# Root values in a PSUM bank, a three-operation Newton step, and layer 2 in quarters, in a four-layer attention kernel

### What is the reference?

```python
x = x + (x @ B[id0].T) @ A[id0].T                      # layer 0: low rank, one of 8 adapters per sequence
x = x + x @ weight[id1].T                              # layer 1: one of 16 full 512 x 512 weights per sequence
x = x + x @ W.T + 0.5 * (x @ lora_A[id2]) @ lora_B.T   # layer 2: shared weight, and a rank-32 part of one of 5 labelers
# layer 3: attention
q, k, v = x @ Wq.T, x @ Wk.T, x @ Wv.T                 # 32 query heads, 8 key and value heads, 128 values each
def _rmsnorm(t, w):
    var = jnp.mean(t * t, axis=-1, keepdims=True)
    return t * jax.lax.rsqrt(var + EPS) * w
q, k = _rope(_rmsnorm(q, q_norm_w), pos), _rope(_rmsnorm(k, k_norm_w), pos)
# scores against 512 cached keys in pages and 32 new ones, masked softmax, values
x = x + o @ Wo.T
```

### Which lines change?

Three things are changed.

First, VAR, NT and RSTD move from SBUF to bank 6 of PSUM (`dve_stat`). SQ, INV and Y0, which ACT writes or reads, stay in SBUF. The Newton step has three operations in place of four: w = (-0.5 v) y, w = w y, r = (w + 1.5) y. The product of line 896 now takes its factor from PSUM.

Second, layer 2 works in four quarters of 256 tokens, each behind its two groups of layer 1. A quarter has its low-rank products in one bank (6 or 7) and its results in two banks (0 and 1, or 2 and 3).

Third, the products of labeler 4 are not summed over the four channel groups on PE: the four matmuls write to four different groups of 32 partitions, and DVE masks and adds all 128 partitions; the rows of `w2b` repeat every 32 partitions, so the next product sums them. ACT copies the high parts of chunk 0 when four additions of layer 2 are done.

```diff
--- before.py
+++ after.py
@@ -103,8 +103,9 @@
-        stat = sb("stat", [P, 2, 6, 4])
-        SQ, VAR, INV, Y0, NT, RSTD = range(6)
+        stat = sb("stat", [P, 2, 3, 4])
+        SQ, INV, Y0 = range(3)
+        VAR, NT, RSTD = range(3)
...
@@ -209,7 +210,7 @@
-        low4 = place("low4", [T], p=R2)
+        low4 = place("low4", [2, T // 4])
...
@@ -284,6 +285,10 @@
+        def dve_stat(p, n):
+
+            return ps[:, 6, 16 * (3 * p + n):16 * (3 * p + n) + 4]
...
@@ -294,6 +299,9 @@
+
+        def quarter(u):
+            return slice(T // 4 * u, T // 4 * (u + 1))
...
@@ -578,8 +586,9 @@
                 if g == 5:
+
+                    act.wait_ge(l2_added, 4)
                     for kc in range(KC):
-                        act.wait_ge(l2_added, kc + 1)
                         nc.scalar.copy(x_hi[:, kc, chunk(0)], x_t[:, kc, chunk(0)]).then_inc(x_hi_ready, 1)
...
@@ -826,23 +835,26 @@
-            def l2_mask(c):
-                dve.wait_ge(l2_low_done, 2 * c + 1)
-                nc.vector.tensor_tensor(seqs(low[:, chunk(c)]), seqs(ps[:, 6]),
-                                        per_seq(mask2[:, 16 * c:16 * c + 16]), ALU.mult)
-                dve.wait_ge(l2_low_done, 2 * c + 2)
-                nc.vector.tensor_tensor(seqs(low4[:, chunk(c)]), seqs(ps[0:R2, 7]),
-                                        per_seq(mask24[0:R2, 16 * c:16 * c + 16]),
+            def l2_mask(u):
+                dve.wait_ge(l2_low_done, u + 1)
+                n = BPT * 2
+                nc.vector.tensor_tensor(seqs(low[:, quarter(u)]), seqs(ps[:, 6 + u % 2, 0:T // 4]),
+                                        per_seq(mask2[:, n * u:n * (u + 1)], n), ALU.mult)
+                nc.vector.tensor_tensor(seqs(low4[:, u % 2]), seqs(ps[:, 6 + u % 2, T // 4:T // 2]),
+                                        per_seq(mask24[:, n * u:n * (u + 1)], n),
                                         ALU.mult).then_inc(l2_low4_masked, 1)
 
-                dve.wait_ge(l2_low4_masked, c + 1)
-                nc.vector.tensor_tensor(low[0:R2, chunk(c)], low[0:R2, chunk(c)], low4[:, chunk(c)],
+                dve.wait_ge(l2_low4_masked, u + 1)
+                nc.vector.tensor_tensor(low[:, quarter(u)], low[:, quarter(u)], low4[:, u % 2],
                                         ALU.add).then_inc(l2_low_masked, 1)
 
-            def l2_add(c):
-                dve.wait_ge(l2_done, c + 1)
-                for oc in range(KC):
-                    add_to_x(oc, oc, c, l2_added)
+            def l2_add(u):
+                dve.wait_ge(l2_done, u + 1)
+                for o in range(2):
+                    cols = x_t[:, 2 * o:2 * o + 2, quarter(u)]
+                    nc.vector.tensor_tensor(
+                        cols, cols, ps[:, 2 * (u % 2) + o].rearrange("p (k t) -> p k t", k=2),
+                        ALU.add).then_inc(l2_added, 1)
 
             def x_low(c):
                 for kc in range(KC):
@@ -865,19 +877,15 @@
             rope_tables()
-            for g in range(4):
-                add_l1(g)
-            l2_mask(0)
-            add_l1(4)
-            add_l1(5)
-            l2_add(0)
-            add_l1(6)
-            x_low(0)
-            add_l1(7)
-            l2_mask(1)
-            l2_add(1)
+            for u in range(4):
+                add_l1(2 * u)
+                add_l1(2 * u + 1)
+                l2_mask(u)
+                l2_add(u)
+                if u == 2:
+                    x_low(0)
             for kc in range(KC):
-                dve.wait_ge(l2_added, KC + kc + 1)
+                dve.wait_ge(l2_added, 8)
                 nc.vector.tensor_copy(x_hi[:, kc, chunk(1)], x_t[:, kc, chunk(1)]).then_inc(x_hi_ready, 1)
             x_low(1)
 
@@ -895,30 +903,28 @@
                     heads(r_out[:, p]), heads(r_cos[:, p]),
-                    stat[:, p, RSTD].unsqueeze(2).to_broadcast([P, 4, HD]), ALU.mult).then_inc(rn_done, 1)
+                    dve_stat(p, RSTD).unsqueeze(2).to_broadcast([P, 4, HD]), ALU.mult).then_inc(rn_done, 1)
 
             def newton_step(m, t):
 
                 dve.wait_ge(y0_done, m + 1)
-                y, v = stat[:, t % 2, Y0], stat[:, t % 2, VAR]
-                w, r = stat[:, t % 2, NT], stat[:, t % 2, RSTD]
-                nc.vector.tensor_tensor(w, y, y, ALU.mult).then_inc(newton, 1)
-                dve.wait_ge(newton, 3 * m + 1)
-                nc.vector.tensor_tensor(w, w, v, ALU.mult).then_inc(newton, 1)
-                dve.wait_ge(newton, 3 * m + 2)
-                nc.vector.tensor_scalar(w, w, -0.5, 1.5, ALU.mult, ALU.add).then_inc(newton, 1)
-                dve.wait_ge(newton, 3 * m + 3)
-                nc.vector.tensor_tensor(r, y, w, ALU.mult).then_inc(rstd_done, 1)
+                y, v = stat[:, t % 2, Y0], dve_stat(t % 2, VAR)
+                w, r = dve_stat(t % 2, NT), dve_stat(t % 2, RSTD)
+                nc.vector.scalar_tensor_tensor(w, v, -0.5, y, ALU.mult, ALU.mult).then_inc(newton, 1)
+                dve.wait_ge(newton, 2 * m + 1)
+                nc.vector.tensor_tensor(w, w, y, ALU.mult).then_inc(newton, 1)
+                dve.wait_ge(newton, 2 * m + 2)
+                nc.vector.scalar_tensor_tensor(r, w, 1.5, y, ALU.add, ALU.mult).then_inc(rstd_done, 1)
 
                 first = isinstance(j, int) and j == 0
                 p = t % 2
                 dve.wait_ge(sq_done, m + 1)
-                nc.vector.tensor_scalar(stat[:, p, VAR], stat[:, p, SQ], 1.0 / HD, EPS,
+                nc.vector.tensor_scalar(dve_stat(p, VAR), stat[:, p, SQ], 1.0 / HD, EPS,
                                         ALU.mult, ALU.add).then_inc(var_done, 1)
                 dve.wait_ge(var_done, m + 1)
-                nc.vector.reciprocal(stat[:, p, INV], stat[:, p, VAR]).then_inc(inv_done, 1)
+                nc.vector.reciprocal(stat[:, p, INV], dve_stat(p, VAR)).then_inc(inv_done, 1)
                 if not (first and t < 2):
 
                     dve.wait_ge(rn_done, m - 1)
@@ -1075,51 +1081,36 @@
 
-            def l2_low(c):
-                pe.wait_ge(l1_added, 4 * (c + 1))
-                if c:
-
-                    pe.wait_ge(l2_low_masked, c)
-                for n, (cols, o) in enumerate(((slice(0, P), ps[:, 6]), (slice(P, N2 * R2), ps[0:R2, 7]))):
+            def layer2(u):
+                pe.wait_ge(l1_added, 2 * (u + 1))
+                if u >= 2:
+
+                    pe.wait_ge(l2_low_masked, u - 1)
+                    pe.wait_ge(l2_added, 2 * (u - 1))
+                x = x_t[:, :, quarter(u)]
+                for kc in range(KC):
+                    mm(ps[:, 6 + u % 2, 0:T // 4], w2a[:, kc, 0:P], x[:, kc], kc == 0, kc == KC - 1)
+                for kc in range(KC):
+                    ins = mm(ps[R2 * kc:R2 * (kc + 1), 6 + u % 2, T // 4:T // 2], w2a[:, kc, P:N2 * R2], x[:, kc],
+                             True, True)
+                ins.then_inc(l2_low_done, 1)
+                for oc in range(KC):
+                    o = ps[:, 2 * (u % 2) + oc // 2, T // 4 * (oc % 2):T // 4 * (oc % 2 + 1)]
                     for kc in range(KC):
-                        ins = mm(o, w2a[:, kc, cols], x_t[:, kc, chunk(c)], kc == 0, kc == KC - 1)
-                    ins.then_inc(l2_low_done, 1)
-
-            def l2_base(c, oc):
-                if c:
-
-                    pe.wait_ge(l2_added, oc + 1)
-                for kc in range(KC):
-                    mm(ps[:, oc], w2[:, kc, tile(oc)], x_t[:, kc, chunk(c)], kc == 0, False)
-
-            def l2_delta(c):
-                pe.wait_ge(l2_low_masked, c + 1)
-                for oc in range(KC):
-                    ins = mm(ps[:, oc], w2b[:, tile(oc)], low[:, chunk(c)], False, True)
+                        mm(o, w2[:, kc, tile(oc)], x[:, kc], kc == 0, False)
+                    if oc == 0:
+                        pe.wait_ge(l2_low_masked, u + 1)
+                    ins = mm(o, w2b[:, tile(oc)], low[:, quarter(u)], False, True)
                 ins.then_inc(l2_done, 1)
 
             pe.wait_ge(l0_added, TC * KC)
-            for g in range(4):
+            for g in range(TT):
                 l1_group(g)
                 l1_turn(g)
-            pe.wait_ge(w2_in, 16 * 6)
-            l2_low(0)
-            l1_group(4)
-            l1_turn(4)
-            l2_base(0, 0)
-            l2_base(0, 1)
-            l1_group(5)
-            l1_turn(5)
-            l2_base(0, 2)
-            l2_base(0, 3)
-            l2_delta(0)
-            for g in (6, 7):
-                l1_group(g)
-                l1_turn(g)
-            l2_low(1)
-            for oc in range(KC):
-                l2_base(1, oc)
-            l2_delta(1)
+                if g == 1:
+                    pe.wait_ge(w2_in, 16 * 6)
+                if g % 2:
+                    layer2(g // 2)
 
             def project(t, par, n_w=None):
 
@@ -1154,7 +1145,7 @@
 
-                        pe.wait_ge(l2_added, KC + t + 1)
+                        pe.wait_ge(l2_added, 6 if t < 2 else 8)
                     else:
 
```

### Where does the old version spend its time?

One profiled execution on the slowest core, in us unless ns is written; L12 is line 12 of the kernel. 1 busy time (PEld: TensorE's weight loads), 2 busy tenths in 40 slices (PEclk: granted clock), 3 DMA queues, 4 the chain that ended last, 5 costly groups with the idle time before them and its releaser, 6 DMA issues.

```text
span 1365.3 us, 29869 instructions
## 1 busy us (share of the span) xinstructions
PE 1254.3 (92%) x8304; PEld 1081.9 (79%) x8304; DVE 884.9 (65%) x2272; ACT 776.0 (57%) x2242; POOL 744.8 (55%) x742
## 2 busy tenths in 40 slices
PE   5599888887778898999999999999999999999998
PEld 2133666665556687999999999999999999888886
DVE  4112999999999922677777777777777777422222
ACT  0001444444444434888888888888888888522331
POOL 0001455555555544677677777767777777522421
PEclk9799999999999998999999999999999999999999
DMA  9991132222222277888888888888888888444442
GB/s 353 397 398 41 35 92 91 90 88 92 92 92 92 92 235 273 258 283 269 269 279 269 275 276 268 270 282 265 279 266 280 263 270 262 119 140 142 154 126 90
DMA packets 197008, 280.20 MB, mean 205 GB/s; under 512 B 15971, under 2 KB 159843, under 8 KB 190180
## 3 DMA queue, kind: packets, MB, share of 16 engines
q1 hardware_dynamic: 177138, 211.93, 47.1%
q0 software_dynamic: 18432, 67.12, 15.4%
q10 hardware_dynamic: 1394, 0.62, 0.2%
HBM read 235.56 MB, written 44.04 MB: 205 GB/s over the span
## 4 chain that ended last, share of the span: by engine, by line
PE 68%; DVE 21%; DMA 5%; issue 4%; POOL 1%; SPq 1%; ACT 1%; DVEq 0%; POOLq 0%; ACTq 0%
PE ps L1036 55%; PE ps L1217 10%; DVE stat L907 3%; DVE r_sin L926 3%; DVE stat L905 3%; DMA w_exp<-in_l_w 3%; DVE r_out L896 3%; DVE stat L909 3%; DVE r_cos L926 2%; PE ps L1207 2%; DMA v_new_dram<-v_st 1%; DVE stat L918 1%; DVE stat L911 1%; POOL r_cos L485 0%; POOL w_lo L472 0%
## 5 line engine op out<-in xcount | busy, mean ns | idle before, releaser
L503 POOL TENSOR_TENSOR k_lo<-k_buf,k_hi 128x544 fp32r<-128x544 f32 x256 | 346.3, 1356 | 133.1 <-ACT k_hi L637 131.0
L1036 PE MATMUL ps<-v_buf,pt 128*128 128x128 f32 x2560 | 329.2, 276 | 4.7 <-DMA v_buf<-v_new_dram 4.3
L1036 PEld LDWEIGHTS ps<-v_buf,pt 128*128 128x128 f32 x2560 | 307.3, 193 | 5.2 <-issue 5.2
L472 POOL TENSOR_TENSOR w_lo<-w_in,w_hi 128x256 fp32r<-128x256 f32 x160 | 125.5, 806 | 227.9 <-ACT w_hi L589 227.9
L976 DVE CUSTOM_DVE_ANT_0 sm<-ps,mask 128x544 f32<-128x544 f32 x256 | 184.0, 719 | 82.1 <-PE ps L1036 81.0
L655 ACT ACTIVATE pr<-sm,sm_min 128x544 f32<-128x544 f32 x256 | 191.9, 750 | 7.0 <-issue 0.9
L665 ACT COPY pt<-ps 128x384 f32<-128x384 f32 x256 | 122.8, 480 | 112.5 <-PE ps L1217 93.2
L1217 PE MATMUL ps<-consts_sb,pr 128*128 128x128 f32 x1280 | 182.1, 273 | 1.7 <-ACT pr L655 1.6
L485 POOL TENSOR_TENSOR r_cos<-r_cos,r_sin 128x256 f32<-128x256 f32 x80 | 88.3, 1103 | 170.8 <-DVE r_sin L926 170.8
L1036 PE MATMUL ps<-w_hi,x_hi 128*128 128x512 f32 x384 | 161.8, 421 | 14.4 <-POOL w_lo L472 13.5
L1036 PE MATMUL ps<-k_hi,q_hi 128*128 128x288 f32 (+1 forms) x512 | 169.1, 330 | 0.0
(11 more groups left out here) (95 smaller groups left out, 2383.6 us busy)
## 6 DMA issues: line engine op xcount, KB each, us to landing
k_buf<-in_k_t SPq DMA_DIRECT2D x512, 128.0 KB
w_exp<-in_l_w SPq DMA_DIRECT2D x32, 1024.0 KB, 12.4
w_in<-in_l_w SPq DMA_DIRECT2D x20, 1024.0 KB, 5.0
qk_dram<-qk_st SPq DMA_DIRECT2D x80, 256.0 KB, 2.3
q_st<-qk_dram SPq DMA_DIRECT2D x32, 512.0 KB
o_dram<-o_st SPq DMA_DIRECT2D x32, 512.0 KB
o_in<-o_dram SPq DMA_DIRECT2D x16, 1024.0 KB, 5.8
v_new_dram<-v_st SPq DMA_DIRECT2D x16, 256.0 KB, 5.6
```

The lines of the kernel that those rows point to most:

```text
L472: nc.gpsimd.tensor_tensor(w_lo[par][:, cols], w_in[:, cols], w_hi[par][:, cols].bitcast(F32), ALU.subtract).then_inc(w_lo_done, 1)
L503: nc.gpsimd.tensor_tensor(k_lo[:, e % KRING], k_buf[b2][:, :, k], k_hi[:, e % KRING].bitcast(F32), ALU.subtract).then_inc(k_lo_done, 1)
L1036: return nc.tensor.matmul(o, lhsT, rhs, start=start, stop=stop)
```

### How fast was the old version?

| | |
|---|---|
| median of 3 runs | 1368.84 us (1368.44 to 1369.94) |
| the profiled execution | 1367.17 us |
| its span, first to last instruction | 1365.3 us |
| busy in the span | PE 1254.3, DVE 884.9, ACT 776.0, POOL 744.8 us |
| mean granted clock of TensorE | 0.982 of full speed |
| DMA | 280.20 MB |
| transfers of layer 1's weights | 32 of 1 MB, median 12.4 us from issue to landing |

### Did it help?

The edit saved 7.9% of the run time.

The changed kernel takes 1262.79 us (median of 4 runs, 1259.63 to 1263.73), the kernel before 1369.39 in the same comparison (4 runs, 1368.44 to 1372.22): a ratio of 0.921, 95% interval 0.919 to 0.924, so 107 us less. The forecast was 1264. The profiled execution took 1261.92, with a span of 1260.1.

The account below looks back on a forecast made before the run. DVE was taken to bound the projections at 4.27 us a tile; PE's 3.19 over 80 tiles plus 16.0 us from layer 2 puts the second v tile 104.4 us earlier: span 1260.9, forecast 1264, range 1256 to 1294.

Parts of the forecast that it names:

- The bound: Projections: DVE sets the pace at 4.27 us a tile; after the change PE does, at 3.19.
- The hold and what lifts it: Newton step: three operations of about 0.65 us end with POOL's; one of two inputs in PSUM frees them.
- the second rival: Projections: POOL still holds DVE operations touching `stat`, only a free operation is saved; 1337 us, chance 0.07.
- The price of PSUM: Small DVE operations through PSUM: between nothing and 0.19 us more each; the forecast took the lower end.
- DVE's 2.57 and the cover: Projections: DVE's new tile is 2.57 us, leaving 0.62 us of cover under PE's 3.19.
- The first sum at 0.73: POOL in the projections: its first sum, 1.11 us because DVE held it too, becomes about 0.73.
- Layer 2: Before the projections: quarters of 10.96 us, quarter 0 in idle time; first q/k matmul at 120.75, gain 16.0 us.
- a wait for `w_exp` in front of group 7: Layer 1 weight loads: a wait before group 6 or 7 would show the prediction wrong; none was counted.
- busy without a gap from 66 us: Sign of being right: PE has no gap from 66 us to the v tiles.
- The slower case: Newton chain: PSUM write and signal cost 0.45 us more each, a tile is 4.82; 1394 us, chance 0.03.
- the PSUM price: Projections: PSUM writes cost their upper bound, DVE stays the bound at 3.52 a tile; 1290 us, chance 0.20.
- layer 2 giving less: Layer 2: quarter 0 at the low clock takes 21.9 us, 1274; nothing gained there, 1280; chance 0.04.

Follow-up runs that it names:

- the last runs: Changed kernel with one more small SBUF operation per tile in POOL's second sum: TENSOR_SCALAR 1269.81 us, RECIPROCAL 1265.42, TENSOR_TENSOR 1266.69.

### Why was the prediction right?

**The bound.** That DVE set the pace of the projections, and PE's 3.19 us would follow, is borne out: (376.13 - 121.73) / 80 = 3.18 us a tile, with PE busy 253.00 of 253.00 us.

**The hold and what lifts it.** Shown by undoing each part: four operations in PSUM run unheld, three in SBUF are held. My condition, two SBUF inputs or a TENSOR_SCALAR from SBUF to SBUF, stood, and in the kernel before it holds tile by tile, not only in the earlier trace rows: whichever of lines 905, 907, 909 and 911 started inside a POOL operation took 0.645 us or more (79, 80, 60 and 21 of 80 times), and whichever did not took 0.153 to 0.173. What I had not said is that the start must lie inside POOL's operation and not in its last 0.06 us, the seam. So I expected the variance to be held in every tile with two pieces, where it starts at a seam, which made one expectation 11 us too high (1308); another was 13 too high (1357) because it left the tiles with two pieces out. The rule that I put beside the second rival, from the Trainium skill's page "SBUF — State Buffer", section "Who interferes with whom", names this condition, and it agrees with all three of the last runs: 626 ns for the TENSOR_SCALAR, which it says can contend, 620 for the operation with two SBUF inputs, which it says does, and 178 for one that it doesn't list.

**The price of PSUM.** The one number that no row of before had. Between nothing and 0.19 us I took nothing, and it is nothing: 0.15 to 0.18 us for the five small operations, 0.68 for the scaled product, where unheld ones in SBUF took 0.15 to 0.18 and 0.68 before. So the fixed part that the Trainium skill's page "VectorE: DVE Perf Modes", section "The TRN2 errata", gives for PSUM, 0.065 us over SBUF, isn't seen here, as I had weighed it, neither in the durations nor from start to start (variance to reciprocal 0.20 us, with the variance in SBUF or in PSUM). Had it been 0.19, a tile of DVE would have been 3.52, and the run with six more operations, at 3.80, says what comes of that: an over-full DVE shows in the time at once.

**DVE's 2.57 and the cover.** With six more operations of 0.20 DVE's tile should be 3.77, and 3.76 to 3.80 is what it was in most tiles; three more fit. The idle time of 0.56 leaves 2.65 of 3.21 us: 0.08 more than 2.57, since the variance no longer overlaps the operation ahead of it.

**POOL.** The first sum at 0.73 was foretold, and the run with the factor in SBUF shows the cause: 1.11 again. No wait of PE for `w_lo` followed.

**Layer 2.** Predicted 16.0 us, measured 15.0. The quarter is 11.3 us (42.48 to 53.77), not 10.96: the low-rank products take 2.53 to 2.56 (2.5 from start to start) instead of 2.21. In the kernel without the side-by-side form they take 3.84 (3.8 from start to start) where the same working gives 3.5, so the missing 0.3 isn't that form's. Quarter 0's excess went into the wait for group 3. Behind it the quarters were 0.37, 0.36 and 0.08 us longer than I had them, group 7 followed group 6 after 5.34 us instead of 4.93, of which it waited 0.34 for its weights, and group 3 had begun 0.24 earlier: together 0.98, the difference between 121.73 and 120.75. The projections, at 3.18 a tile instead of 3.19, gave most of it back: first v matmul 376.13, predicted 375.95. Two errors of one microsecond cancelled; that the sum came so close is luck to that extent.

One step of this part was wrong. I had counted no wait for the loads, since a median of 12.4 us to landing brings group 7's weights 5.6 us ahead of PE, and I had put a wait for `w_exp` in front of group 7 among the signs of being wrong. It came: group 5 ended at 86.11 and PE could go on at 104.91, 18.8 us later. In that stretch the DMA engines were busy all the time (share 1.01, 424 GB/s), so this load stood behind others, and a median over all 32 transfers says little of it. In this run it cost 0.34 us, in the others of the same form up to 0.69. The loads are now level with PE there. Nor was PE "busy without a gap from 66 us": from 66.0 to 121.5 us it was busy 50.57 of 55.50 us. The rest is mostly the waits for ACT and DVE behind the groups, 0.7 to 0.8 us each, which my 4.93 and 5.78 us held already, so they cost nothing against the forecast.

**The rivals.** The hold not lifted (1337), the slower case (1394) and the PSUM price (1290) are excluded by the durations; layer 2 giving less (1274 to 1280) by 15.0 us. One part of that rival did show: in four of the experiments group 3, not quarter 0, ran at a lower clock after its wait (5.3 us instead of 3.64; granted clock 0.68 while it ran), and their first q/k matmul came 3.0 to 4.4 us later than in the changed kernel, not 10.

### What carries over to other kernels?

When many small operations of VectorE have equal size and unequal duration, lay their ends beside those of GpSimd: if they coincide, the operations are held, and moving one of two inputs to a free corner of PSUM lifts it, for GpSimd's operations too where they were the ones held (0.73 instead of 1.11 us). Here that was worth 91 us of 1371, and one operation fewer brought nothing on top that shows: 3.18 us per tile with four and with three. Before such a move read how far the next engine is behind (3.19 against 4.27 us a tile here): that is all it can bring, and the distance from the new tile to that engine's (2.57 against 3.19) is the cover in which a price of the move may hide. A gap in front of a transfer is worth filling with independent work cut to its size, as the quarters of layer 2 are.

### What did the runs show of the hardware that I had not expected?

- A RECIPROCAL of 128x4 from SBUF to SBUF was never held by GpSimd (177 to 180 ns in 80 times), while a TENSOR_SCALAR of the same size in the same place always was (524 to 636).
- A TENSOR_SCALAR of 128x4 from SBUF to PSUM wasn't held (0.15 to 0.17 us in 59 starts inside a GpSimd operation).
- Two GpSimd operations in a row leave a seam: a VectorE operation that started at it took 0.16 us, and a held one ended there (310.66), though GpSimd's next had begun (310.60).
- An operation with two SBUF inputs was held even where it wrote to PSUM (0.66 us).
- With six more operations per tile (390 records per pass of its loop) VectorE stood 3.2 to 3.5 us at each of three returns of its loop, with 21 packets of instructions in the stage instead of 6; with 294 records per pass it did not. After the first of these stalls PE, which had stood 3.80 us, ran at the lower clock: its matmuls of 128x512 took 0.63 us at 256 us instead of 0.40, with a granted clock of 0.54 from 255.4 to 259.1 us.
- A wait that is already met cost VectorE 0.05 us (0.59 us for twelve).
